# Reordering TensorE's work in the feed-forward and at the start of the second expert stage of a fused transformer block

## The chip, the cores and the metric

One NeuronCore of a Trainium2 chip runs the whole block as one program. Its engines are TensorE (PE), VectorE (DVE), ScalarE (ACT), GpSimd (POOL) and SyncE (SP), which here only issues DMAs. Each has its own stream of instructions, and they meet at semaphores. The metric is the device time of the program in microseconds, the median of the runs shown. Everything is fp32 except for a few bf16 operands in the attention and in the ranks of the experts.

## The reference

Three layers follow each other on x of 2048 rows by 128 columns, with a plain layer norm ahead of each:

```python
x = x + 0.5 * ffn_ref(_layernorm(x), Wr, Wu, Wg, Wd, Wu_s, Wg_s, Wd_s)   # first expert stage
x = x + attn_ref(_layernorm(x), ...)     # 16 heads of 8, window of 125, then a 512 wide gelu MLP
x = x + 0.5 * ffn_ref(_layernorm(x), ...)                                # second expert stage
```

Inside `ffn_ref`, the logits of a row are x @ Wr (8 wide), the probabilities their softmax, and the expert is the largest one. One of seven experts (the eighth adds nothing) computes `(x @ Wu[j]) * silu(x @ Wg[j]) @ Wd[j]`, and its result is scaled by twice the probability. A shared expert of the same shape (128 to 512 to 128) is added for every row. Inside `attn_ref` the MLP is `gelu(h2 @ w1.T + b1) @ w2.T + b2`, scaled by ls2 and added to the rows, where h2 is another layer norm.

## The kernel before

The program is four blocks one after the other, each with its own set of semaphores and with all engines meeting at its end: `moe` for the first expert stage (tag m1), `attention`, `ffn`, and `moe` again for the second expert stage (tag m2). The order of the work on each engine is written out by hand as Python loops. The 2048 rows are 16 tiles of 128, handled in four groups of four tiles (512 rows). Group 3 is the last one to come out of the attention.

**Feed-forward (`ffn`, lines 1267 to 1440).** For each group g TensorE makes four up products of 512 columns (L1418, two instructions each, eight in the rows), ScalarE applies gelu (L1381), and `down(g)` makes sixteen products of 128 columns (L1408, 32 instructions). VectorE adds the result to the rows (L1360). As soon as a group is added, VectorE also makes the layer norm with which the next block begins: `bn_stats` (L661), `bn_aggr` (L664), one add (L666), then a power on GpSimd (L1328), then four `tensor_scalar` that write the normalised rows h (L669). TensorE turns these rows over (`turn`, four transposes, L1397) and ScalarE copies them out (L1374). The norms run in the order group 3 (for the feed-forward itself), 0, 1, 2, so that `turn(1)` turns group 0 and so on. On TensorE the order at the end of one pass of the loop is the turn first and the down products behind it:

```python
                if g >= 2:
                    turn(g - 1)
                if g >= 1:
                    down(g - 1)
            down(NCH - 1)
            turn(NCH - 1)
```

`turn(n)` waits for the rows h of norm n. VectorE can begin norm g + 1 only behind the add of group g, and that waits for `down(g)`. GpSimd works between its powers on the residual (L1333, L1334).

**Second expert stage (`moe` with tag m2, `first` false).** Groups 0 to 2 come in normalised and turned. Group 3 is normalised here (L414 to L425, the power at L320), turned (L557) and copied out by ScalarE (L347). TensorE makes the logits of all groups (`logits(g)`, L564, four products of 8 columns for each group, two instructions each), with groups 0 and 1 ahead of the turn of group 3, and 2 and 3 behind it. From the logits VectorE makes the maximum (L437), the differences (L438, input of the exponentials), and the one-hot table (L450). ScalarE makes the exponentials (L352), whose sum and reciprocal are the probabilities (L453, L454). Those are not read before the results are combined at the end. TensorE ranks the rows (`rank`, L591 and L593, 17 bf16 instructions), and VectorE turns the ranks into the place of each row (L460 to L473, `put_at`) and into the expert of each tile (L475 to L479). With `put_at` GpSimd scatters the 16 tiles to DRAM (L326), SP loads them back sorted (L292), and then 22 tiles of sorted rows run through the experts (L612, L623, L633).

Meanwhile the shared expert runs. Its step k is `pe_up(k)` on TensorE (L121 and L122, two products of 512 columns, two instructions each), `act_silu(k)` on ScalarE (L140) and `dve_mult(k)` on VectorE (L147). There are two buffers, so `pe_up(k)` waits for `dve_mult(k - 2)`. Four steps make a group, then come `pe_down` (L132, 32 instructions) and `dve_add` (L153). In the second stage twelve steps run ahead of the experts (`FRONT_STEPS`) and four behind them. `pe_down(0)` is issued behind `pe_up(5)` and `pe_down(1)` behind `pe_up(9)`. VectorE's order is: logits, one-hot, probabilities, `dve_mult(0)`, places and experts of the tiles, `dve_mult(1)`, and on. Behind `dve_mult(4)` VectorE loads registers and copies expert weights (L496). TensorE's is: logits 0 and 1, turn, logits 2 and 3, `pe_up(0)`, rank, `pe_up(1)`, and on. The first expert tile needs `dve_add(1)` and the first sorted rows. Behind its last silu of the front, ScalarE loads the tiles' experts into registers (L363) and then copies the first turned tile out (L359). The compiler puts a table load on ScalarE ahead of the first function that needs another table.

Of the kernel before, what the change touches and what calls it, by code (L numbers as in the profile page):

```python
# [9 lines left out]
ALU = mybir.AluOpType  # L10
ACT = mybir.ActivationFunctionType
AX = mybir.AxisListType
# [144 lines left out]
BUSY_STACK, BUSY_STEP = 56, 3  # L157
FRONT = 2
FRONT_STEPS = HC * FRONT + 4
BACK = FRONT  # L160


# [20 lines left out]
def moe(nc, C, W, x_sb, z, tag, x_in, x_out):  # L183
# [10 lines left out]
    with ctx:  # L194
        def sb(name, shape, dt=fp32):
            return ctx.enter_context(nc.sbuf_tensor(f"{tag}_{name}", shape, dt))
# [16 lines left out]
        lg = sb("lg", [P, NT, NE])  # L213
        top = sb("top", [P, NT])
        ex = sb("ex", [P, NT, NE])
        prob = C.prob
        onehot = sb("onehot", [P, NT + 1, NE], bf16)
        cnt = sb("cnt", [P, NE, NT])
# [120 lines left out]
        @block.scalar  # L339
        def _(act):  # L340
            if first:
                C.load_consts(act)

            def evac_hT(n):
                g = NORM_FROM + n
                act.wait_ge(s_tr, n + 1)
                act.activation(hT[:, 512 * g:512 * g + 512], [pX, pAT][g % 2][:, :], ACT.Copy).then_inc(s_hT, 1)  # L347

            for n in range(NCH - NORM_FROM):
                evac_hT(n)  # L350
            act.wait_ge(s_ex_in, 1)
            act.activation(ex[:, :, :], lg[:, :, :], ACT.Exp).then_inc(s_ex, 1)  # L352

            for k in range(front_steps):
                shared.act_silu(act, k)

            def evac_xsT(i):
                act.wait_ge(e_tr, i + 1)
                act.activation(xsT[:, i % 2, :], pX[:, 0:P], ACT.Copy).then_inc(e_xsT, 1)  # L359

            regs = [act.alloc_register(f"{tag}_act_expert{i}") for i in range(NS)]
            act.wait_ge(s_eid, 1)
            act.load(regs, eid[0:1, 0:NS])  # L363
            expert = [act.snap(x, donate=True, min_val=0, max_val=NX - 1) for x in regs]

            def copy_down(i):
                if i < 2 and first:
                    act.wait_ge(C.s_w[2], 16 * 3)
                if i >= 2:
                    act.wait_ge(e_dn, i - 1)  # L370
                act.activation(wdn[:, i % 2, :], W.Wd[:, bass.ds(expert[i] * HID, HID)], ACT.Copy  # L371
                               ).then_inc(e_wdn, 1)

            def store_y(i):
                act.wait_ge(e_dn, i + 1)
                if i >= 4:
                    act.wait_ge(s_ys[i % 4], 16 * (i // 4))
                act.activation(ys[:, i % 4, :], pY[i % 2][:, 0:P], ACT.Copy).then_inc(e_y, 1)  # L378

            evac_xsT(0)  # L380
            evac_xsT(1)
            copy_down(0)
            for i in range(NS):
                act.wait_ge(e_up, i + 1)
                if i >= 2:
                    act.wait_ge(e_a, i - 1)
                else:
                    act.wait_ge(shared.a_ready, front_steps)
                act.activation(sg[:, i % 2, :], pG[i % 2][:, :], ACT.Silu).then_inc(e_silu, 1)  # L389
                if i >= 2:  # L390
                    store_y(i - 2)
                if i + 2 < NS:
                    evac_xsT(i + 2)
                if i + 1 < NS:
                    copy_down(i + 1)
            store_y(NS - 2)
            store_y(NS - 1)
            act.wait_ge(e_a, NS)
            for k in range(front_steps, shared.steps):
                shared.act_silu(act, k)  # L400

        @block.vector
        def _(dve):
# [18 lines left out]
            def normalize(g):  # L422
                dve.wait_ge(s_rstd, g - NORM_FROM + 1)
                for t in range(CH * g, CH * g + CH):
                    dve.tensor_scalar(h[:, t, :], x_sb[:, t, :], mv[:, t, 0:1], rstd[:, t:t + 1],  # L425
                                      ALU.subtract, ALU.mult).then_inc(s_h, 1)

            statistics(NORM_FROM)
            for g in range(NORM_FROM, NCH):
                if g + 1 < NCH:  # L430
                    statistics(g + 1)
                normalize(g)


            plog = pR[:, 0:NT * NE].rearrange("p (t e) -> p t e", e=NE)
# [13 lines left out]
            ch.link(dve.tensor_scalar(top[:, :], top[:, :], float(NE), None, ALU.add))  # L449
            dve.tensor_tensor(onehot[:, 0:NT, :], iota, top[:, :].unsqueeze(2).to_broadcast([P, NT, NE]),  # L450
                              ALU.is_equal).then_inc(s_oh, 1)
            dve.wait_ge(s_ex, 1)
            ch.link(dve.tensor_reduce(prob[:, :], ex[:, :, :], AX.X, ALU.add))  # L453
            ch.link(dve.reciprocal(prob[:, :], prob[:, :]))  # L454
            shared.dve_mult(dve, 0)


            ranks = pR[:, 256:256 + (NT + 1) * NE].rearrange("p (t e) -> p t e", e=NE)
# [7 lines left out]
            ch.link(dve.tensor_tensor(base[:, :], ends[:, :], tiles[:, :], ALU.subtract))  # L466
            ch.link(dve.tensor_scalar(base[:, :], base[:, :], float(P), None, ALU.mult))
            ch.link(dve.memset(base[:, NX:NE], float(PAST)))
            ch.link(dve.tensor_tensor(ex[:, :, :], ranks[:, 0:NT, :],
                                      base[:, :].unsqueeze(1).to_broadcast([P, NT, NE]), ALU.add))  # L470
            ch.link(dve.tensor_tensor(ex[:, :, :], ex[:, :, :], onehot[:, 0:NT, :], ALU.mult))
            ch.link(dve.tensor_reduce(slot[:, :], ex[:, :, :], AX.X, ALU.add))
            dve.tensor_copy(put_at[:, :], slot[:, :]).then_inc(s_put_at, 1)  # L473

            ch.link(dve.tensor_tensor(past[:, :, :],  # L475
# [19 lines left out]
                for k, w in enumerate((W.Wg, W.Wu)):  # L495
                    dve.tensor_copy(wup[:, i % 2, k, :], w[:, bass.ds(expert[i] * HID, HID)]).then_inc(e_wup, 1)  # L496

            for k in range(1, front_steps):
                shared.dve_mult(dve, k)
                if k % HC == 2 and k > HC:  # L500
                    shared.dve_add(dve, k // HC - 1)
                if k == HC and not first:
                    load_experts()
                    copy_up(0)
                    copy_up(1)
# [39 lines left out]
        def _(pe):  # L545
# [14 lines left out]
            def logits(g):  # L560
                if g >= NORM_FROM:
                    pe.wait_ge(s_hT, g - NORM_FROM + 1)
                for t in range(CH * g, CH * g + CH):
                    last = pe.matmul(pR[:, NE * t:NE * t + NE], hT[:, P * t:P * t + P], W.Wr[:, :],  # L564
                                     start=True, stop=True)
                if g == NCH - 1:
                    last.then_inc(s_lg, 1)

            if first:
                turn(0)  # L570
                turn(1)
                pe.wait_ge(C.s_w[0], 16)
                logits(0)
                turn(2)
                logits(1)
                turn(3)
            else:
                logits(0)
                logits(1)
                turn(0)  # L580
            logits(2)
            logits(3)
            if first:
                pe.wait_ge(C.s_w[1], 16 * 3)
            shared.pe_up(pe, 0)


            def rank():
# [7 lines left out]
                last.then_inc(s_rank, 1)  # L596

            rank()
            for k in range(1, front_steps):
                shared.pe_up(pe, k)  # L600
                if k % HC == 1 and k > HC:
                    shared.pe_down(pe, k // HC - 1)
# [682 lines left out]
def ffn(nc, C, W, x_sb, z):  # L1285

    ctx = ExitStack()
    with ctx:
        def sb(name, shape, dt=fp32):
            return ctx.enter_context(nc.sbuf_tensor(f"ffn_{name}", shape, dt))  # L1290
# [97 lines left out]
        @block.tensor  # L1388
        def _(pe):
            ident = C.c[:, Consts.IDENT:Consts.IDENT + P]  # L1390

            def turn(n):
                pe.wait_ge(s_h, CH * n + CH)
                if n >= 2:
                    pe.wait_ge(s_hT, n - 1)
                for j in range(CH):
                    last = pe.transpose(pT[n % 2][:, P * j:P * j + P], h[:, CH * norms[n] + j, :], ident)  # L1397
                last.then_inc(s_tr, 1)

            def down(g):  # L1400
                pe.wait_ge(s_g, HC * g + HC)
                if g == 0:
                    pe.wait_ge(s_w, 1)
                if g >= 2:
                    pe.wait_ge(s_add, g - 1)
                for j in range(CH):
                    for c in range(HC):
                        last = pe.matmul(pY[g % 2][:, P * j:P * j + P], fT[:, g % 2, c, P * j:P * j + P],  # L1408
                                         W.w2T[:, c, :], start=c == 0, stop=c == HC - 1)
                last.then_inc(s_dn, 1)  # L1410

            for g in range(NCH):
                if g == NCH - 1:
                    pe.wait_ge(s_hT, 1)
                for c in range(HC):
                    if g >= 1:
                        pe.wait_ge(s_g, HC * (g - 1) + c + 1)
                    pe.matmul(pF[c][:, :], W.w1T[:, P * c:P * c + P], hT[:, 512 * g:512 * g + 512],  # L1418
                              start=True, stop=True).then_inc(s_up, 1)
                    if g == 1 and c == 1:  # L1420
                        turn(0)
                if g >= 2:
                    turn(g - 1)
                if g >= 1:
                    down(g - 1)
            down(NCH - 1)
            turn(NCH - 1)

# [156 lines left out]
```

## Time and profile before

| | us |
|---|---|
| median of 3 runs | 512.32 |
| lowest and highest run | 511.68, 513.82 |
| the profiled execution | 512.82 |
| its span, first to last instruction | 511.0 |
| TensorE busy | 429.0 (84%) |
| VectorE busy | 283.2 (55%) |
| ScalarE busy | 199.5 (39%) |
| GpSimd busy | 165.6 (32%) |
| mean granted clock of TensorE, share of full speed | 0.939 |

The span is 1.8 us shorter than the execution's own time. The rest lies ahead of the first instruction and behind the last. Times in the rows are counted from the start of the span. The feed-forward runs from about 343.0 to 385.1, the second expert stage from 385.5 to 511.0. An idle time in brackets is the time in which the engine did nothing ahead of the row, and behind the arrow stands what it waited for.

### The profile page before, as it was taken

To read this page: it belongs to the slowest core of one execution; us is meant where nothing else is said; L and a number is where in the kernel's file an instruction comes from. 1 tells how busy PE (TensorE), PEld (TensorE's weight loads), DVE (VectorE), ACT (ScalarE), POOL (GpSimd) and SP (SyncE) were. 2 spreads that over 40 slices of the span, in tenths; PEclk is the share of its full clock that TensorE was granted. 3 is DMA by queue.
4 is the path that set the end of the run, shared out by engine and by line. 5 is a ranking of instruction groups with operands and counts; after the bars stand their busy time and mean duration, and the time that the engine had idled before them with its cause. 6 is when DMAs were issued, how large, how long until landed. Compare 5 with 4: busy or idle time off the path is not lost. (4 is left out here: it accounts for less than half of the span.)

```text
span 511.0 us, 12556 instructions
## 1 busy us (share of the span) xinstructions
PE 429.0 (84%) x4859; PEld 316.9 (62%) x4859; DVE 283.2 (55%) x1109; ACT 199.5 (39%) x440; POOL 165.6 (32%) x222
## 2 busy tenths in 40 slices
PE   0986799998997867867988797879777898999995
PEld 0845699994563244534645465545566466999974
DVE  7452346553794777677757677225444542556534
ACT  1220254553200055533646576655213212454530
POOL 4147033333151641452154211005230470233330
PEclk9999799999998988996899899899896998999999
DMA  9995940002705032022003100000000014000023
GB/s 244 161 333 181 268 125 22 28 27 71 198 13 153 2 106 65 5 74 64 4 4 106 36 5 4 4 3 1 0 2 0 27 52 120 17 28 21 27 78 114
DMA packets 42858, 35.68 MB, mean 70 GB/s; under 512 B 4752, under 2 KB 37392, under 8 KB 42704
## 3 DMA queue, kind: packets, MB, share of 16 engines
q1 hardware_dynamic: 40080, 29.42, 22.6%
q0 software_dynamic: 2432, 5.00, 3.0%
q8 instruction: 38, 0.62, 0.5%
q10 hardware_dynamic: 288, 0.47, 0.3%
q14 instruction: 20, 0.16, 0.1%
HBM read 17.34 MB, written 11.05 MB: 56 GB/s over the span
## 5 line engine op out<-in xcount | busy, mean ns | idle before, releaser
L623 PE MATMUL m_bank<-m_xsT,m_expert_up 128*128 128x128 f32 x704 | 89.0, 282 | 0.0
L1086 DVE CUSTOM_DVE_ANT_0 att_shared_sg<-att_scores,masks 128x188 bf16<-128x188 f32 (+1 forms) x256 | 73.9, 345 | 22.6 <-PE att_scores L1206 19.9
L623 PEld LDWEIGHTS m_bank<-m_xsT,m_expert_up 128*128 128x128 f32 x704 | 85.5, 199 | 0.0
L992 ACT ACTIVATE att_shared_aT<-att_turned 128x512 f32<-128x512 f32 (+1 forms) x128 | 67.8, 583 | 40.0 <-PE att_turned L1241 39.7
L169 POOL DMA_INDIRECT m_results<-expert_results,row_of_slot x44 | 42.2, 959 | 84.2 <-ACT expert_results L378 81.5
L518 DVE TENSOR_TENSOR m_aT<-m_bank,m_sg 128x512 f32<-128x512 f32 x44 | 30.4, 691 | 64.1 <-ACT m_sg L389 64.1
L633 PE MATMUL m_bank<-m_expert_down,m_aT 128*128 128x128 f32 x352 | 46.7, 276 | 1.0 <-DVE m_aT L518 1.0
L1258 PE MATMUL att_out<-att_shared_aT,att_v_ones 128*16 128x128 f32 x992 | 43.1, 294 | 3.8 <-issue 1.5
L633 PEld LDWEIGHTS m_bank<-m_expert_down,m_aT 128*128 128x128 f32 x352 | 42.8, 192 | 1.4 <-DVE m_aT L518 1.4
L326 POOL DMA_INDIRECT m_sorted_rows<-h_rows,m_put_at x32 | 31.1, 972 | 37.7 <-DVE m_put_at L473 28.5
L359 ACT ACTIVATE m_xsT<-m_bank 128x128 f32<-128x128 f32 x44 | 12.2, 277 | 66.8 <-PE m_bank L612 65.6
L147 DVE TENSOR_TENSOR m_shared_aT<-m_bank,m_sg 128x512 f32<-128x512 f32 x24 | 16.3, 687 | 32.3 <-ACT m_sg L140 32.3
L140 ACT ACTIVATE m_sg<-m_bank 128x512 f32<-128x512 f32 x24 | 14.3, 597 | 46.2 <-PE m_bank L122 46.2
L925 POOL TENSOR_TENSOR att_rstd<-att_mv,consts 128x4 f32<-128x4 f32 x11 | 11.2, 1015 | 58.5 <-DVE att_mv L1044 58.5
L1258 PEld LDWEIGHTS att_out<-att_shared_aT,att_v_ones 128*16 128x16 f32 x992 | 23.0, 100 | 10.8 <-issue 3.3
L121 PE MATMUL m_bank<-moe_hT,Wg_s 128*128 128x512 f32 x48 | 27.0, 645 | 2.6 <-DVE m_shared_aT L147 2.6
L1206 PE MATMUL att_scores<-att_k_stack,att_q_stack 64*64 64x188 bf16 (+1 forms) x480 | 22.7, 265 | 7.3 <-DVE att_mx L1086 7.0
L389 ACT ACTIVATE m_sg<-m_bank 128x512 f32<-128x512 f32 x44 | 25.9, 590 | 6.6 <-PE m_bank L623 6.6
L371 ACT ACTIVATE m_expert_down<-Wd 128x512 f32 x44 | 27.4, 623 | 0.1
L496 DVE COPY m_expert_up<-Wu 128x512 f32 x44 | 26.5, 601 | 0.0
L132 PEld LDWEIGHTS m_bank<-Wd_s,m_shared_aT 128*128 128x128 f32 x192 | 22.2, 192 | 6.4 <-issue 4.2
L122 PE MATMUL m_bank<-moe_hT,Wu_s 128*128 128x512 f32 x48 | 26.0, 625 | 0.0
(169 smaller groups left out, 728.1 us busy)
## 6 DMA issues: line engine op xcount, KB each, us to landing
att_k_stack<-att_split SPq DMA_DIRECT2D x24, 128.0 KB, 2.5
att_q_stack<-att_split SPq DMA_DIRECT2D x24, 128.0 KB, 2.4
m_sorted_rows<-m_xs SPq DMA_DIRECT2D x2, 1419.0 KB, 17.2
m_xs<-m_sorted_rows SPq DMA_DIRECT2D x4, 516.0 KB, 5.1
m_results<-zeros SPq DMA_DIRECT2D x2, 1024.0 KB, 8.8
z_rows<-m_results SPq DMA_DIRECT2D x8, 256.0 KB, 3.8
Wg<-L_ffn_Wg SPq DMA_DIRECT2D x1, 1792.0 KB, 21.2
Wu<-L_ffn_Wu SPq DMA_DIRECT2D x1, 1792.0 KB, 18.6
```

The costliest lines, as they stand in the source:

```text
L121: pe.matmul(self.pG[k % 2], self.W.Wgs[:, P * j:P * j + P], self.hT[:, self.rows(c)], start=True, stop=True)
L122: pe.matmul(self.pU[k % 2], self.W.Wus[:, P * j:P * j + P], self.hT[:, self.rows(c)], start=True, stop=True).then_inc(self.up_done, 1)
L169: pool.indirect_dma_start(C.y_dram[tag], bass.IndirectOffsetOnAxis(C.row_of[:, i:i + 1], 0), C.ys[:, i % 4, :], None).then_inc(C.y_stored[ ...
L326: pool.indirect_dma_start(C.hs_dram[tag], bass.IndirectOffsetOnAxis(put_at[:, t:t + 1], 0), C.h_numbered[:, t, :], None).then_inc(s_scat, 16)
L371: act.activation(wdn[:, i % 2, :], W.Wd[:, bass.ds(expert[i] * HID, HID)], ACT.Copy).then_inc(e_wdn, 1)
L496: dve.tensor_copy(wup[:, i % 2, k, :], w[:, bass.ds(expert[i] * HID, HID)]).then_inc(e_wup, 1)
L518: dve.tensor_tensor(aT[:, i % 2, :, :], pU[i % 2][:, :].rearrange("p (c r) -> p c r", r=P), sg[:, i % 2, :].rearrange("p (c r) -> p c r", ...
L623: last = pe.matmul(bank_of[i % 2][:, P * c:P * c + P], wup[:, i % 2, k, P * c:P * c + P], xsT[:, i % 2, :], start=True, stop=True)
L633: last = pe.matmul(pY[i % 2][:, 0:P], aT[:, i % 2, c, :], wdn[:, i % 2, P * c:P * c + P], start=c == 0, stop=c == HC - 1)
L992: act.activation(dst, src, ACT.Exp).then_inc(s_exp, 1)
L1086: dve.tensor_tensor_reduce(junk[:, n % 4, keys], pS[bank % 3][:, i, keys], table, 1.0, -3e38, ALU.add, ALU.max, mx[:, t % 4, col:col + 1]) ...
L1258: last = pe.matmul(pO[32 * g:32 * g + 2 * HD, P * b:P * b + P], va[:, (t - s) % 3, 4 * b + g, :], pt[:, (2 * k + r) % 4, i, s, :], start=s ...
```

## The change

In the feed-forward's loop `down(g - 1)` is issued ahead of `turn(g - 1)`. In the second expert stage, TensorE makes logits 2 ahead of the turn, `pe_up(0)` between the turn and logits 3, and `pe_up(1)` ahead of the ranks. VectorE makes `dve_mult(0)` ahead of everything on the logits, `dve_mult(1)` where `dve_mult(0)` stood, and the probabilities behind `dve_mult(6)`. ScalarE makes the exponentials between `act_silu(5)` and `act_silu(6)`. A new small buffer `at` takes the place of `ex` in the computation of the places, because `ex` is now still wanted. The first expert stage keeps its order.

```diff
+EXP_BEHIND = 6
@@ moe, buffers
+        at = sb("at", [P, NT, NE])
@@ moe, scalar
-            act.wait_ge(s_ex_in, 1)
-            act.activation(ex[:, :, :], lg[:, :, :], ACT.Exp).then_inc(s_ex, 1)
-
+            exp_behind = 0 if first else EXP_BEHIND
             for k in range(front_steps):
+                if k == exp_behind:
+                    act.wait_ge(s_ex_in, 1)
+                    act.activation(ex[:, :, :], lg[:, :, :], ACT.Exp).then_inc(s_ex, 1)
                 shared.act_silu(act, k)
@@ moe, vector
+            if not first:
+                shared.dve_mult(dve, 0)
...
-            dve.wait_ge(s_ex, 1)
-            ch.link(dve.tensor_reduce(prob[:, :], ex[:, :, :], AX.X, ALU.add))
-            ch.link(dve.reciprocal(prob[:, :], prob[:, :]))
-            shared.dve_mult(dve, 0)
+            def probabilities():
+                dve.wait_ge(s_ex, 1)
+                ch.link(dve.tensor_reduce(prob[:, :], ex[:, :, :], AX.X, ALU.add))
+                ch.link(dve.reciprocal(prob[:, :], prob[:, :]))
+
+            if first:
+                probabilities()
+            shared.dve_mult(dve, 0 if first else 1)
...
-            for k in range(1, front_steps):
+            for k in range(1 if first else 2, front_steps):
                 shared.dve_mult(dve, k)
+                if k == EXP_BEHIND and not first:
+                    probabilities()
@@ moe, tensor
             else:
                 logits(0)
                 logits(1)
+                logits(2)
                 turn(0)
-            logits(2)
+                shared.pe_up(pe, 0)
+            if first:
+                logits(2)
             logits(3)
...
-            shared.pe_up(pe, 0)
+            shared.pe_up(pe, 0 if first else 1)
...
             rank()
-            for k in range(1, front_steps):
+            for k in range(1 if first else 2, front_steps):
                 shared.pe_up(pe, k)
@@ ffn, tensor
+                if g >= 1:
+                    down(g - 1)
                 if g >= 2:
                     turn(g - 1)
-                if g >= 1:
-                    down(g - 1)
             down(NCH - 1)
             turn(NCH - 1)
```

## Rows read from the trace of the kernel before

**Rows 1.** Chain of waits in order of time (start, length), second expert stage.

```profile
397.38 0.61 ACT m_sg L140
...
398.09 0.69 DVE m_shared_aT L147
...
402.76 1.13 PE m_bank L121 x2
...
404.75 0.86 PE m_bank L121 x2
...
426.26 1.12 ACTq L363
```

**Rows 2.** Timeline of the feed-forward (start, length, engine, line, idle before).

```profile
362.63 0.74 PE L1397 MATMUL ffn_bank<-consts,h_rows 128*128 128x128 f32 x4 [3.14 <-DVE h_rows L669]
...
363.16 5.33 PE L1408 MATMUL ffn_bank<-w2T_sb,ffn_fT 128*128 128x128 f32 x32
...
368.32 3.60 PE L1418 MATMUL ffn_bank<-moe_hT,w1T_sb 128*128 128x512 f32 x8
368.52 0.69 DVE L1360 TENSOR_TENSOR x_rows<-ffn_bank,x_rows 128x512 f32<-128x512 f32 x1 [5.95 <-PE ffn_bank L1408]
...
371.87 3.13 DVE L669 TENSOR_SCALAR h_rows<-x_rows,ffn_mv,ffn_rstd 128x128 f32<-128x128 f32 x4 [1.13 <-POOL ffn_rstd L1328]
...
375.06 0.65 PE L1397 MATMUL ffn_bank<-consts,h_rows 128*128 128x128 f32 x4 [3.14 <-DVE h_rows L669]
...
375.55 7.31 PE L1408 MATMUL ffn_bank<-w2T_sb,ffn_fT 128*128 128x128 f32 x64
...
379.32 0.69 DVE L1360 TENSOR_TENSOR x_rows<-ffn_bank,x_rows 128x512 f32<-128x512 f32 x1 [4.32 <-PE ffn_bank L1408]
...
384.54 0.60 ACT L1374 ACTIVATE moe_hT<-ffn_bank 128x512 f32<-128x512 f32 x1 [8.19 <-PE ffn_bank L1397]
```

**Rows 3.** Timeline of the second expert stage, from its first logits to its places.

```profile
385.50 2.23 PE L564 MATMUL m_bank<-Wr,moe_hT 128*128 128x8 f32 x16 [1.00 <-PEq L1288]
...
389.41 1.12 PE L557 MATMUL m_bank<-consts,h_rows 128*128 128x128 f32 x4 [1.68 <-DVE h_rows L425]
...
390.32 3.42 PE L564 MATMUL m_bank<-Wr,moe_hT 128*128 128x8 f32 x16
...
393.78 0.29 DVE L437 TENSOR_REDUCE m_top<-m_bank 128x16 f32<-128x128 f32 x1 [4.42 <-PE m_bank L564]
...
395.55 0.29 DVE L450 TENSOR_TENSOR m_onehot<-consts,m_top 128x128 bf16<-128x128 f32 x1
...
396.07 0.25 DVE L454 RECIPROCAL prob<-prob 128x16 f32<-128x16 f32 x1
...
397.24 0.70 PE L593 MATMUL m_bank<-m_onehot,ones 128*128 128x128 bf16 x16
...
401.24 0.17 DVE L473 CAST m_put_at<-m_slot 128x16 uint32<-128x16 f32 x1
```

**Rows 4.** Windows: busy time of each engine (count), granted clock, DMA share, GB/s.

```profile
387.00:397.20 10.20, 8.52 (x29) 6.17 (x29) 3.46 (x14) 3.47 (x4) 1.01 (x1) 0.50 0.01 2
428.00:431.30 3.30, 3.30 (x17) 3.30 (x17) 0.00 (x0) 0.79 (x2) 0.38 (x2) 0.50 0.60 142
```

**Rows 5.** Timeline, GpSimd's first copy out of the sorted rows.

```profile
425.48 0.18 POOL L331 COPY row_of_slot<-m_xs 128x2 uint32<-128x2 uint32 x1 [3.65 <-DMA m_xs<-m_sorted_rows]
```

**Rows 6.** Timeline of ScalarE: table loads, the exponentials, and the seventh shared silu.

```profile
178.65 1.28 ACT L992 ACT_TABLE_LOAD   x1
179.95 0.66 ACT L992 ACTIVATE att_shared_aT<-att_turned 128x256 f32<-128x256 f32 x2
...
394.43 0.31 ACT L352 ACTIVATE m_ex<-m_lg 128x128 f32<-128x128 f32 x1 [1.97 <-DVE m_lg L438]
394.75 1.28 ACT L140 ACT_TABLE_LOAD   x1
...
413.51 0.60 ACT L140 ACTIVATE m_sg<-m_bank 128x512 f32<-128x512 f32 x1 [4.69 <-PE m_bank L122]
```

More of the change, by code:

```diff
@@ L468, in _ @@
             ch.link(dve.memset(base[:, NX:NE], float(PAST)))
-            ch.link(dve.tensor_tensor(ex[:, :, :], ranks[:, 0:NT, :],
+            ch.link(dve.tensor_tensor(at[:, :, :], ranks[:, 0:NT, :],
                                       base[:, :].unsqueeze(1).to_broadcast([P, NT, NE]), ALU.add))
-            ch.link(dve.tensor_tensor(ex[:, :, :], ex[:, :, :], onehot[:, 0:NT, :], ALU.mult))
-            ch.link(dve.tensor_reduce(slot[:, :], ex[:, :, :], AX.X, ALU.add))
+            ch.link(dve.tensor_tensor(at[:, :, :], at[:, :, :], onehot[:, 0:NT, :], ALU.mult))
+            ch.link(dve.tensor_reduce(slot[:, :], at[:, :, :], AX.X, ALU.add))
             dve.tensor_copy(put_at[:, :], slot[:, :]).then_inc(s_put_at, 1)
```

## The prediction

> **What bounds the kernel now.** I read the page first. It has TensorE busy for 84% of the span, so I ask where it is not busy, or busy at the low clock, in the two stretches that the diff touches. Then I read the chain that ended last, in order of time. It goes back only to the barrier at 385.5, and from there it is nearly all TensorE. Its pieces on other engines lie between 397.4 and 402.8 and just behind 426 [rows 1]. Last come the timelines of the two stretches and the windows with the granted clock.
>
> In the feed-forward the reader is to see that a ring of work, not one engine, sets the time [rows 2]. TensorE waits 3.14 us for the rows h ahead of the first turn, twice (362.63 and 375.06). The down products stand in its queue behind the turn, though nothing that they need is late. VectorE in turn can't add a group and start the next norm before its down products are done. It waits 5.95 us at 368.52 and 4.32 us at 379.32. Each group so pays down, add, norm, turn one after the other. One of the two down groups behind a wait also ran slow. The one at 363.16 took 5.33 us, where two at 375.55 took 7.31 together, 3.65 each.
>
> In the second expert stage [rows 3] TensorE waits 1.68 us for the rows of group 3 and then works at a granted clock of 0.50, its 1.2 GHz level, from 387.0 to 397.2 [rows 4]. Before the clock fell it had done only transposes and logits with waits between. It made 3.42 us of logits at the low level without a rise, and the clock came back near the end of `pe_up(0)`. That step took from 393.78, where the logits were done, to 397.38, where its silu began, so 3.60 us. VectorE's chain (mult 0 at 398.09, the places, the experts, mult 1) then holds `pe_up(3)` until 402.76 [rows 1]. From there TensorE has no gap until the front ends.
>
> **Part 1, the feed-forward.** No instruction is added. Down 1 can start when TensorE fell idle, 362.63 - 3.14 = 359.5, and without the idle stretch I give it the fast 3.65. It ends at 363.1, where rows h of the running norm were ready at 362.6, so VectorE is free and add 1 starts at 363.15 in place of 368.52. From add 1 to the next turn's rows it took 375.06 - 368.52 = 6.54, of which the four writes of h are 3.13 at 371.87, beside GpSimd's residual. That work keeps its place beside them, so I keep the 6.54, and h is ready at 369.7. TensorE meanwhile does turn 1 (0.7, to 363.8), the up products (3.60, to 367.4), and down 2 (3.65, to 371.05), with no wait. Turn 2 now stands behind down 2, and its rows have been ready for over 1 us. Add 2 starts at 371.1 in place of 379.32. Down 3 ends at 371.05 + 0.65 + 3.65 = 375.4, just ahead of the last rows h. From add 2 to the last copy it took 384.54 - 379.32 = 5.22, and the copy 0.60, so the block ends at 376.9 in place of 385.14. That is **8.2 us**. What is moved past what: the turns and ScalarE's copies of them, which nobody reads before the next block. They are due at about 364 and 372 and cost nothing. If VectorE's norm were to take longer than the products between (7.95), turn 2 would wait again and down 3 behind it. The bounds are the two waits alone, 6.3, and 8.2 with another 1 us if the last wait closes too, 9.2. I take 8.2, since each of its terms is a row.
>
> **Part 2, the start of the second expert stage** (in times of the trace before, to be shifted by part 1). Eight instructions of logits 2 move into the wait of 1.68. They cost half of 2.23, so 1.1, at the high clock, or half of 3.42, so 1.7, at the low one. That just fits, so the turn stays at 389.41 to 390.5. Then comes `pe_up(0)`, 3.60 at the low clock, to 394.1, and logits 3. The logits are done at 395.25 if the clock is back by then (1.1), at 395.8 if not (1.7). So the one-hot chain starts at least 1.5 us later than in the trace before (393.78), and the table is ready 2.06 later (395.84 - 393.78), at 397.35. VectorE has done mult 0 in its wait by then. TensorE's `pe_up(1)` takes 1.8 at the high clock (half of the 3.60 for four up products, rows 2), to 397.05. Silu and mult 1 take 0.65 and 0.7, to 398.4. The rank (0.70 and its first product, 0.8, rows 3) runs beside them, 397.4 to 398.2. VectorE's places start at 398.4 in place of 398.78, 0.4 earlier. From there to the release of TensorE it took 402.76 - 398.78 = 3.98, now with mult 2 in the place of mult 1. So TensorE is released at 402.4, but one step further on, at `pe_up(4)`, which started at 404.75. Less 0.3 for the first product behind a wait (1.13 against 0.86, rows 1) this is 2.05 us.
>
> Who is late next: the sorted rows. They hang on `put_at` [rows 3], which comes only 0.4 earlier. The first loaded rows were there at 425.48 [rows 5], now 425.1, and turned some 0.4 later, at 425.5. ScalarE was ready for them at 426.26 + 1.12 = 427.4 [rows 1], now 425.35. GpSimd's sixteen scatters and SP's four loads are unchanged and bind by a hair, so the experts start 427.4 - 425.5 = **1.9 us** earlier.
>
> The probabilities (one reduction and one reciprocal, 395.84 to 396.32, 0.5 us, rows 3) leave VectorE's early chain, where they lay in its wait for silu 0, so nothing is gained. Behind mult 6 they push the add and mult 7, for which `pe_up(9)` waits. I put 0.1 on it, within 0 and 0.5. It is covered here by the sorted rows and counts nothing in the sum. The exponentials go where ScalarE waited 4.69 us behind silu 5, during `pe_down(0)` [rows 6]. Two table loads of 1.28 and 0.31 of exponentials are 2.9, so the cover holds with 1.8 to spare. In exchange the load of the silu table lies in the early wait. The experts' stage and the tail are moved whole. The first expert stage keeps its order, and `at` in the place of `ex` costs nothing.
>
> A load was followed by its function 0.02 us behind it (178.65 + 1.28, then 179.95), and the load at 394.75 began 0.01 behind the exponentials [rows 6]. So I take 1.28 for a switch. The most that rows leave room for is the time from that load to the next silu, 397.38 - 394.75 = 2.63, as that silu waited for TensorE too. The pair would then take 2 x 2.63 + 0.31 = 5.6, and silu 6 would be 0.9 late. The Trainium skill, in ScalarE: Activation LUTs, section What ACT_TABLE_LOAD costs, speaks for that end: it counts 1.38 us of drain on top of the load for every switch, 2.66 in all. The pair of rows at 178.65, where the function follows at once, does not show the drain.
>
> Bounds of part 2: with `pe_up(0)` wholly at the high clock everything behind it is 1.8 earlier, a gain of 3.7. If the clock stays low through `pe_up(1)`, logits 3 end at 395.8, `pe_up(1)` at 399.4, and mult 1 at 400.75, so the places are 2.0 later and the sorted rows then bind, a loss of 0.4. I take the middle, as in the trace the clock came back around the end of one full step.
>
> **The sum.** 8.2 + 1.9 = 10.1 off the profiled execution's 512.8 is 502.7. That execution is 0.5 above the median of the runs (512.32), and 502.2 is what I give.
>
> **The rivals.**
> 1. *The low clock eats part 2.* It stays low through `pe_up(1)`, since logits do not raise it: 502.2 + 1.9 + 0.4 = 504.5. For it: 3.42 us of logits left it low. Against it: one step was enough. 0.15.
> 2. *The experts start at the high clock.* They began with 3.3 us at 0.50 [rows 4], at half speed, so worth 1.65, and in moving the stage this may go: 500.5. For it: one of the two equal waits in the feed-forward left the products behind it slow and the other did not. Against it: the gap ahead of the experts stays. 0.2.
> 3. *The feed-forward is bound by VectorE and GpSimd.* Only the two waits go, 6.3 in place of 8.2: 504.1. It needs norm 2 to be slower than the 6.54 it took. 0.08.
> 4. *A table switch takes up to 2.63*, silu 6 is late by 0.9, and `pe_up(8)` waits for its product: 503.1. Against it: the load at 178.65. 0.06. This is the end that the Trainium skill's page speaks for.
> 5. *Slower.* Place: TensorE's front of the second expert stage. With logits between the steps and a longer stretch of light work ahead of them, the clock does not rise until the experts. Each of `pe_up(2)` to `pe_up(11)` then costs 1.8 more, each of two down groups 1.7 (5.33 against 3.65), and with the 2.3 of rival 1 that is 23.7: 526. It decides if the clock isn't back by the end of `pe_down(0)`, when 2.3 + 7.2 + 1.7 = 11.2 has eaten the 10.1. Against it: after `pe_up(0)` the steps are dense, as before. 0.02.
> 6. *Part 1 does not do what it says*, as the down products wait for something else (gelu, the bank's add): 502.2 + 8.2 = 510.4. Against it: behind the turn at 362.63 they started at once. 0.02.
>
> The forecast itself has 0.47.
>
> **How the numbers follow.** The likeliest case gives 502.2. Below it lies rival 2, with half of the 1.8 of an early clock 499.7. Above it rivals 1, 3 and 4 reach 504.5, and with 0.3 for their bounds 504.8. Rivals 5 and 6 and pairs of the others stay outside. 0.5% is 2.6 us, about what a measurement of this kernel can tell from no change, so faster is all below 509.8: 0.96. Rival 6 is at 510.4, 0.02 for no change, and rival 5 is 0.02 for slower.
>
> **What would show it.** Part 1: no idle ahead of the turns at L1397 except the last, four down groups of 3.6 to 3.7 each, adds at about 363.2 and 371.1, and the last copy ending at 376.9. Part 2: three groups of logits in one run, a silu table load alone behind ScalarE's copy, the places 0.4 earlier than before counted from the stage's start, `pe_up(4)` waiting for mult 2, two loads and the exponentials within ScalarE's wait of 4.7, and the first expert product about 1.9 earlier. A wait of turn 2 for rows h would speak for rival 3, a wait ahead of `pe_up(8)` for rival 4, and a granted clock of 0.50 through `pe_up(1)` for rival 1. The forecast is wrong if the feed-forward block shortens by less than 7 us, or the expert stage is not at least 1 us shorter.

## The result, and the profile after

The changed kernel took 499.57 us in the median of 4 runs (497.68 to 501.37), the kernel before 513.07 beside it (511.68 to 514.2). The ratio is 0.9712, with a 95% interval of 0.967 to 0.9755. A second job of 6 runs gave 0.9737 (0.9697 to 0.9777). The forecast had said faster, by 10.1 us. The medians differ by 13.5 us and the two profiled executions by 14.4. 499.57 lies 0.13 under the range's low end of 499.7, where the four runs themselves spread over 3.7. The profiled execution took 498.4, with a span of 496.6.

The lines up to L153 keep their numbers in the changed kernel, and the others named here are higher by 2 to 14. First the feed-forward, in the timeline of the changed kernel. Its first product is at 341.95, at 343.03 in the kernel before.

```profile
358.23 3.73 PE L1422 MATMUL ffn_bank<-w2T_sb,ffn_fT 128*128 128x128 f32 x32
...
361.80 0.60 PE L1411 MATMUL ffn_bank<-consts,h_rows 128*128 128x128 f32 x4
362.00 0.69 DVE L1374 TENSOR_TENSOR x_rows<-ffn_bank,x_rows 128x512 f32<-128x512 f32 x1 [0.52 <-PE ffn_bank L1422]
...
369.25 0.60 PE L1411 MATMUL ffn_bank<-consts,h_rows 128*128 128x128 f32 x4
369.45 0.69 DVE L1374 TENSOR_TENSOR x_rows<-ffn_bank,x_rows 128x512 f32<-128x512 f32 x1 [0.95 <-PE ffn_bank L1422]
...
373.97 0.66 PE L1411 MATMUL ffn_bank<-consts,h_rows 128*128 128x128 f32 x4 [0.55 <-DVE h_rows L683]
374.67 0.60 ACT L1388 ACTIVATE moe_hT<-ffn_bank 128x512 f32<-128x512 f32 x1 [4.18 <-PE ffn_bank L1411]
```

Both turns at L1411 that had a wait of 3.14 us [rows 2] now have none, and the down group that took 5.33 takes 3.73. VectorE's waits for the down products fell from 5.95 and 4.32 to 0.52 and 0.95. Of the three turns shown only the last still waits, 0.55. From the first product to the first logits of the next stage it is 33.68 us in place of 42.47.

The start of the second expert stage, in the timeline of the changed kernel:

```profile
375.63 2.82 PE L575 MATMUL m_bank<-Wr,moe_hT 128*128 128x8 f32 x24 [1.00 <-PEq L1302]
...
379.54 1.11 PE L568 MATMUL m_bank<-consts,h_rows 128*128 128x128 f32 x4 [1.09 <-DVE h_rows L428]
...
383.08 0.95 PE L575 MATMUL m_bank<-Wr,moe_hT 128*128 128x8 f32 x8
...
386.52 0.69 DVE L147 TENSOR_TENSOR m_shared_aT<-m_bank,m_sg 128x512 f32<-128x512 f32 x1
386.63 0.23 PE L605 MATMUL m_bank<-m_onehot,before 128*128 128x136 bf16 x1 [0.77 <-DVE m_onehot L455]
...
390.00 0.17 DVE L482 CAST m_put_at<-m_slot 128x16 uint32<-128x16 f32 x1
...
391.52 1.13 PE L121 MATMUL m_bank<-moe_hT,Wg_s 128*128 128x512 f32 x2 [0.58 <-DVE m_shared_aT L147]
...
414.27 0.30 PE L626 MATMUL m_bank<-consts,m_xs 128*128 128x128 f32 x1 [1.55 <-DMA m_xs<-m_sorted_rows]
414.61 0.28 ACT L362 ACTIVATE m_xsT<-m_bank 128x128 f32<-128x128 f32 x1 [1.25 <-PE m_bank L626]
...
415.11 3.74 PE L637 MATMUL m_bank<-m_xsT,m_expert_up 128*128 128x128 f32 x32
```

Three groups of logits run in one stretch, logits 3 stand behind `pe_up(0)`, and the release of `pe_up(4)` is at 391.52. Counted from the stage's first logits, `put_at` is at 14.37 (15.74 before, rows 3) and the first expert product at 39.48 (427.92 - 385.50 = 42.42 before). What ends the wait ahead of the experts is now the DMA of the sorted rows. The chain of waits has the length of `pe_up(0)`:

```profile
380.65 1.71 PE m_bank L121 x2
382.36 0.90 PE m_bank L122 x2
```

It is 2.61 us, its first half at the low clock and its second at the high one. The windows of the changed kernel (columns as in rows 4) show the clock in `pe_up(0)` and at the experts' start:

```profile
379.00:382.20 3.20, 2.66 (x7) 1.63 (x8) 0.48 (x2) 1.49 (x2) 0.00 (x0) 0.50 0.00 0
...
415.10:418.40 3.30, 3.30 (x31) 3.30 (x31) 0.68 (x2) 1.39 (x3) 0.38 (x2) 1.00 1.09 297
```

The stretch at 1.2 GHz is about 3.4 us, in place of over 10. The experts start at 2.4 GHz and run 31 of TensorE's instructions in 3.3 us, where the kernel before ran 17 [rows 4].

Stage by stage (from the first product of one stage to that of the next, the tail to the end of the span; the two kernels' first profiles), this is where the time went:

| stage | before | after | gain |
|---|---|---|---|
| feed-forward | 42.47 | 33.68 | 8.79 |
| front of the second expert stage | 42.42 | 39.48 | 2.94 |
| 22 expert tiles | 63.56 | 61.93 | 1.63 |
| tail | 19.5 | 19.5 | 0.0 |

They sum to 13.4. The remaining 1.1 between the two spans lies ahead of the feed-forward, in code that is the same. The feed-forward began between 341.8 and 345.3 in the profiles of this study, whatever the kernel, so a difference of up to 3.5 us between two executions says nothing of the change, and the experiments are read by their stages.

### The profile page after: what moved, and what is told of

It reads as the page before. It is cut to its first block and busy times, and to the rows that moved or that the text cites. A ratio compares the mean times of both kernels' runs of the same rounds, so it can differ in the third digit from the quotient of the medians.

```text
span 496.6 us, 12557 instructions
## 1 busy us (share of the span) xinstructions
PE 423.4 (85%) x4859; PEld 311.9 (63%) x4859; DVE 282.6 (57%) x1109; ACT 200.9 (40%) x441; POOL 165.6 (33%) x222
## 5 line engine op out<-in xcount | busy, mean ns | idle before, releaser
L637 PE MATMUL m_bank<-m_xsT,m_expert_up 128*128 128x128 f32 x704 | 86.5, 277 | 0.0
L637 PEld LDWEIGHTS m_bank<-m_xsT,m_expert_up 128*128 128x128 f32 x704 | 83.1, 194 | 0.0
L1272 PEld LDWEIGHTS att_out<-att_shared_aT,att_v_ones 128*16 128x16 f32 x992 | 23.0, 100 | 10.5 <-issue 2.4
```

Of the source, the lines that this page charges most:

```text
L637: last = pe.matmul(bank_of[i % 2][:, P * c:P * c + P], wup[:, i % 2, k, P * c:P * c + P], xsT[:, i % 2, :], start=True, stop=True)
L1272: last = pe.matmul(pO[32 * g:32 * g + 2 * HD, P * b:P * b + P], va[:, (t - s) % 3, 4 * b + g, :], pt[:, (2 * k + r) % 4, i, s, :], start=s ...
```

## The experiments

`b1_before_look`, `b2_before_look`, `p1_again_look`, `x1_exp_early`, `x7_exp_uncovered`, `y0_up0_behind_logits` and `k2_fill_between` are one execution each.

**Each part alone.** `p1_ffn_only` is the kernel before with this edit:

```diff
+                if g >= 1:
+                    down(g - 1)
                 if g >= 2:
                     turn(g - 1)
-                if g >= 1:
-                    down(g - 1)
```

> Part 1 alone, the second expert stage as before. Theory A (the parts add, the feed-forward is worth its own profile's 8.8 us): 8.8 us below the kernel before, ratio 0.983, the feed-forward from its first product to its last copy in 33.3 us. Rival B (the two parts need each other, as the clock in the expert stage's front depends on the work ahead of it): the feed-forward is as short, but the front gives some of it back, total gain 7 or less.

Measured: 503.49 us, ratio 0.9817 (0.977 to 0.9865), so 9.4 us off 513.96 by the ratio (10.5 between the medians). The feed-forward was 33.67 us, 8.8 shorter, and the front 42.45 as before, so A held and B fell. But the experts' stage, of which neither spoke, was 61.93 and not 63.56, and its windows show why:

```profile
419.60:422.90 3.30, 3.30 (x31) 3.30 (x31) 0.69 (x2) 1.39 (x3) 0.38 (x2) 1.00 0.52 140
```

`p2_front_only` is the changed kernel with the feed-forward's edit undone, as above with the signs turned.

> Part 2 alone, the feed-forward as before. Theory A: from the stage's first logits to the first expert product 39.6 to 40.7 us in place of 42.4, with 1.9 to 3.1 us off the whole, ratio 0.994 to 0.996. Theory C (the gain above the forecast is the clock's luck): the place at which the clock comes back lies elsewhere in this profile, and the front's length follows it. Rival B: no gain without part 1, ratio 1.00.

Measured: 510.5 us, ratio 0.9927 (0.9897 to 0.9957), so 3.7 us by the ratio. The front took 40.40 us, a gain of 2.02, and the experts 61.94. A held for the front, and so did what C says of it: its length followed the clock. The whole gained more than A's 3.1, as the experts' stage was 1.6 shorter too. Its windows show `pe_up(0)` wholly at the low clock, and the experts at the high one:

```profile
387.45:394.15 6.70, 6.58 (x20) 4.41 (x20) 1.11 (x4) 1.88 (x2) 0.98 (x1) 0.50 0.00 0
426.15:429.45 3.30, 3.30 (x31) 3.30 (x31) 0.70 (x2) 1.39 (x3) 0.38 (x2) 1.00 1.04 286
```

The ratios multiply to 0.9745, beside 0.9737 for both parts, so that the measurement can't tell them from independent. The stages can: each part alone takes the slow start of the experts away, 1.63, which together they can do only once, and the front gains 0.9 more with both than with part 2 alone.

**The changed kernel again.** `a0_after_again` has no edit.

> The changed kernel again. Theory C: ratio 0.967 to 0.978, while the granted clock in pe_up(0) and at the first expert products differs from the first profile (cold through all of pe_up(0), or 0.50 at the experts' start, or both), and the front is then up to 1 us and the experts' stage 1.6 us longer. Rival D (the denser order holds the clock up at both places every time): both places as in the first profile, front 39.6 us, no 0.50 at the experts' start.

Measured: 500.51 us, ratio 0.9737. The stages were 33.67, 39.54, 61.94 and 19.5, and the windows of `a0_after_again` again show the short low stretch and the fast start:

```profile
382.10:385.30 3.20, 2.73 (x7) 1.70 (x8) 0.42 (x2) 1.56 (x2) 0.00 (x0) 0.50 0.00 0
418.20:421.50 3.30, 3.30 (x31) 3.30 (x31) 0.68 (x2) 1.39 (x3) 0.38 (x2) 1.00 1.06 289
```

So D held and C fell in this profile.

**The kernel before, twice more, and part 1 again.** No edits.

> The kernel before, unchanged, a second profile. Theory G (the first profile had a slow start of the experts by chance, which the other profiles do not share): experts' stage 61.9 us in place of 63.56, the front 42.4 to 42.5, the feed-forward 42.5 or, with both or none of its down groups slow, 44 or 40.7. Rival H (the kernel before starts its experts at 0.50 every time, and the change takes that away): 63.56 again.

> The kernel before, a third profile; as for the second: G 61.9 us for the experts' stage, H 63.56.

> Part 1 alone, a second profile, with the front of the kernel before behind the short feed-forward. G: experts' stage 61.9 and the front 41.5 to 43.5, by the place where the clock comes back; H: 63.56. The feed-forward 33.7 in any case, as it has no waits in which the clock could fall.

Measured: `b1_before_look` had stages of 42.46, 42.43, 63.56 and 19.5, `b2_before_look` 42.45, 42.42, 63.56 and 19.5. The windows of `b1_before_look`:

```profile
387.30:397.50 10.20, 8.50 (x30) 6.16 (x30) 3.50 (x14) 3.47 (x4) 1.01 (x1) 0.50 0.01 2
428.35:431.65 3.30, 3.30 (x17) 3.30 (x17) 0.00 (x0) 0.80 (x2) 0.39 (x2) 0.50 0.58 143
```

and those of `b2_before_look`:

```profile
388.75:398.85 10.10, 8.41 (x28) 6.08 (x28) 3.44 (x14) 3.47 (x4) 1.01 (x1) 0.50 0.01 2
429.65:432.95 3.30, 3.30 (x17) 3.30 (x17) 0.00 (x0) 0.80 (x2) 0.38 (x2) 0.50 0.59 157
```

So for the kernel before H held and G fell. It starts its experts at 0.50 in each of three executions, and the same down group of its feed-forward is the slow one each time (5.33 to 5.34 us). `p1_again_look` had 33.67, 42.43, 61.94 and 19.5, as `p1_ffn_only` had. The 63.56 that its expectation gave to H did not come: the new order of the feed-forward alone takes the slow start away, with the front of the kernel before behind it.

The stages of these pairs and threes of profiles repeat within 0.1 us, so the low clock there goes with the order of the work. One profile shows that chance is not out. `s14_two_more` (below) has the order of the changed kernel up to its twelfth shared step. Yet its feed-forward took 34.82 us, where every other one of this order and without added products took 33.7. Its low stretches at the head of the feed-forward and in the front are twice as long as in the changed kernel, in the windows of `s14_two_more`:

```profile
344.00:350.60 6.60, 6.04 (x7) 2.53 (x8) 5.00 (x14) 3.20 (x4) 4.31 (x5) 0.50 0.00 1
381.50:388.10 6.60, 6.11 (x18) 3.94 (x18) 1.11 (x4) 2.12 (x3) 0.59 (x1) 0.50 0.00 0
```

Its `pe_up(0)` was wholly at 0.50, and `put_at` came at 15.20 in the stage and not at 14.37. So the short low stretch of the changed kernel is likely, not certain.

**Putting the exponentials off.** `x1_exp_early` makes them behind silu 0:

```diff
-            exp_behind = 0 if first else EXP_BEHIND
+            exp_behind = 0 if first else 1
```

> The changed kernel with the exponentials between silu 0 and silu 1 in place of behind silu 5; the probabilities stay behind mult 6. Theory A (putting them off pays, as the table loads then leave the early chain): the exponentials wait for the differences of the logits, the silu table is loaded again behind them, silu 1 is 0.9 us late, and with it mult 1, the places, the sorted rows and the experts: stage time of the first expert product 0.7 to 0.9 us later than in the changed kernel at the same clock. Rival I (it is hidden anyway, and the exponentials needn't have been put off): within 0.2 us.

Measured: the first expert product came at 40.22 in the stage, 0.74 later than in the changed kernel, with the same low stretch in `pe_up(0)`. `put_at` was 0.66 later. A held, I fell. What neither theory had: the experts' stage was 63.56, slow again. The gap on TensorE from the last shared product to the first expert product was 2.47 us, 2.39 in the changed kernel. The clock fell 0.7 us behind the first expert product, where in the kernel before it fell right at it. The window of `x1_exp_early`:

```profile
419.10:422.30 3.20, 3.20 (x17) 3.20 (x16) 0.32 (x1) 0.81 (x2) 0.19 (x1) 0.50 0.85 233
```

`x7_exp_uncovered` makes them one step later, where no down group covers them, and the probabilities behind mult 7:

```diff
-            exp_behind = 0 if first else EXP_BEHIND
+            exp_behind = 0 if first else 7
...
-                if k == EXP_BEHIND and not first:
+                if k == 7 and not first:
```

> The exponentials one step later, between silu 6 and silu 7, where ScalarE waits only 1.12 us and no down group covers it; the probabilities behind mult 7. Theory A (a switch costs its load of 1.28 and nothing more): from silu 6's end to silu 7's start 2.9 us, silu 7 about 1.8 us late, and pe_up(9) waits some 1.6 us for mult 7. Rival E (a switch costs up to 2.63, with the drain that the Trainium skill tells of): 5.6 us from the one silu to the other, pe_up(9) waits some 4.3 us. The experts' start: the sorted rows bind with about 1.5 us to spare on TensorE, so A gives under 0.5 us to the whole, E 2 to 3 us.

ScalarE's timeline in `x7_exp_uncovered`:

```profile
404.52 1.28 ACT L357 ACT_TABLE_LOAD   x1
405.82 0.31 ACT L357 ACTIVATE m_ex<-m_lg 128x128 f32<-128x128 f32 x1
406.14 1.28 ACT L140 ACT_TABLE_LOAD   x1
407.44 1.09 ACT L140 ACTIVATE m_sg<-m_bank 128x512 f32<-128x512 f32 x2
```

From the end of silu 6 (404.51) to the start of silu 7 it is 2.93 us, and this time the next silu had its input and started 0.02 behind the load. So here a switch costs its load of 1.28 and no drain. The 1.38 us that the Trainium skill adds (ScalarE: Activation LUTs, What ACT_TABLE_LOAD costs) do not show here. `pe_up(9)` waited 1.51, as A had it. But A had most of this hidden, and the experts started at 41.12, 1.64 later. TensorE's timeline in `x7_exp_uncovered` says by what:

```profile
419.61 0.28 ACT L362 ACTIVATE m_xsT<-m_bank 128x128 f32<-128x128 f32 x1 [1.17 <-issue]
...
419.94 0.33 PE L626 MATMUL m_bank<-consts,m_xs 128*128 128x128 f32 x1 [1.51 <-ACT m_xsT L362]
```

TensorE's 1.55 us of waiting for the sorted rows was no slack. ScalarE loads registers between its last silu and the copy, which takes the 1.17 us of the first row. In the changed kernel its last silu ended at 413.36, so it was ready at 414.53, less than 0.1 ahead of the first turned tile (414.57). Here the last silu came 1.73 later in the stage, and the experts 1.64 later.

In the changed kernel the exponentials lie where this costs nothing, with the timeline of ScalarE:

```profile
395.87 1.28 ACT L357 ACT_TABLE_LOAD   x1
...
397.17 0.31 ACT L357 ACTIVATE m_ex<-m_lg 128x128 f32<-128x128 f32 x1
...
397.50 1.28 ACT L140 ACT_TABLE_LOAD   x1
...
400.55 0.60 ACT L140 ACTIVATE m_sg<-m_bank 128x512 f32<-128x512 f32 x1 [1.77 <-PE m_bank L122]
```

Of the 4.69 us of waiting [rows 6], 1.77 are left.

**The shared step between the turn and logits 3.** `y0_up0_behind_logits` keeps logits 2 ahead and the exponentials late, and puts the steps back:

```diff
                 turn(0)
-                shared.pe_up(pe, 0)
             if first:
                 logits(2)
             logits(3)
+            if not first:
+                shared.pe_up(pe, 0)
...
-            shared.pe_up(pe, 0 if first else 1)
+            if first:
+                shared.pe_up(pe, 0)
```

and VectorE's mults by one step likewise.

> Part 2 without its moved shared step: pe_up(0) behind logits 3 and mult 0 behind the one-hot table, pe_up(1) behind the ranks; logits 2 ahead of the turn and the exponentials put off stay. Theory A (one more step ahead of the places is what pays): the places come earlier or at the same time as in the changed kernel, but TensorE is released one step short, so that the experts' start is bound by ScalarE behind the last silu again and lies 0.5 to 1.2 us later than in the changed kernel (stage time 40.0 to 40.7 in place of 39.5). Rival F (the sorted rows bind, so an earlier put_at pays more): the experts start 0.5 us or more earlier than in the changed kernel.

Measured: the experts started at 41.73, 2.25 later than in the changed kernel and 0.7 earlier than in the kernel before. ScalarE's copy ended TensorE's wait again (1.49), so A had the mechanism. But A wanted the places no later than in the changed kernel, and `put_at` came at 15.01, 0.64 later. The size is also more than it said, and the clock is in it. The window of `y0_up0_behind_logits`:

```profile
382.20:392.30 10.10, 8.86 (x35) 5.67 (x36) 3.85 (x14) 2.48 (x3) 0.00 (x0) 0.50 0.01 2
```

TensorE waited 0.69 for ScalarE's copy ahead of logits 3, and these 8 instructions came ahead of the step. The low clock then lasted over 10 us as before, and reached into `pe_up(1)`. TensorE was released 0.64 later (16.53 in the stage against 15.89), and one step short. A step takes 1.72, so the two make 2.36 of which 2.25 show. How much of the 0.64 is the clock was not separated, nor what logits 2 ahead and the late exponentials each bring to the 0.7 over the kernel before.

**Filling the waits.** `k1_busy_fill` and `k2_fill_between` add throw-away products to the changed kernel, and the output does not depend on them:

```diff
                 logits(2)
+                keep_busy(pe, C, pG[1][:, :], 4)
                 turn(0)
...
+            if not first:
+                keep_busy(pe, C, pAT[:, :], 6)
             pe.wait_ge(shared.added, FRONT)
```

> The changed kernel with throw-away bf16 products where TensorE waits: 4 between logits 2 and the turn, 6 ahead of the first expert's transpose, each about 0.22 us at the high clock. If the low clock costs the front what I read from its rows (0.8 us of pe_up(0) and some of the turn), and if the fill is enough to hold it up, the front is 0.8 to 1.8 us shorter than the changed kernel's and the experts never start at 0.50: ratio 0.967. If the fill is not enough, or the sorted rows bind alone, the same as the changed kernel within 0.3 us.

```diff
-                logits(0)
-                logits(1)
-                logits(2)
+                for g in range(3):
+                    keep_busy(pe, C, pG[1][:, :], 2 - g // 2)
+                    logits(g)
                 turn(0)
@@ ffn
             turn(NCH - 1)
+            keep_busy(pe, C, pF[0][:, :], 4)
```

> The changed kernel with throw-away products spread over the light work: 4 behind the feed-forward's last turn, 2, 2 and 1 ahead of logits 0, 1 and 2. If the clock falls because transposes and logits with waits between them are too little work, these 9 products (0.22 us each) hold it at 1.00 through pe_up(0), which then takes 1.8 us in place of 2.6, and the experts start 1 to 1.3 us earlier. If they are still too little, a stretch of 0.50 shows as before and the stage is 0 to 0.3 us longer.

Measured: `k1_busy_fill` 499.74 us, ratio 0.9745 (0.9704 to 0.9786), with stages of 33.67, 39.63, 61.94 and 19.5, so nothing gained. `k2_fill_between` (499.98) had 34.38 and 38.99: the front 0.5 shorter, the meeting at the end of the feed-forward 0.7 later, as TensorE came to it late. The window of `k2_fill_between` still shows a low stretch:

```profile
380.40:383.60 3.20, 3.20 (x10) 2.19 (x10) 0.60 (x3) 1.37 (x2) 0.00 (x0) 0.50 0.00 0
```

The fill was too little to hold the clock, as its expectation allowed.

**Two more steps ahead of the experts.** `s14_two_more`:

```diff
-FRONT_STEPS = HC * FRONT + 4
+FRONT_STEPS = HC * FRONT + 6
...
-                if k % HC == 1 and k > HC:
+                if k % HC == 1 and HC < k < HC * (FRONT + 1):
                     shared.pe_down(pe, k // HC - 1)
...
-                if k % HC == 1:
+                if k == HC * NCH - 2:
                     pe.wait_ge(e_y, NS)
...
-                if k == HC * NCH - 3:
+                if k == HC * NCH - 2:
                     combine(0)
```

> The changed kernel with 14 shared steps ahead of the experts in place of 12, and 2 behind them in place of 4. If TensorE's 1.55 us of waiting for the sorted rows is free, these two steps (3.44 us) cost only 1.9 us there and save 3.44 in the tail: 1.5 us below the changed kernel, ratio 0.970 to 0.971. If the tail is bound by the results that come back from DRAM, the saving there is less than 3.44 and the whole within 0.5 us of the changed kernel.

Measured: 502.04 us, ratio 0.9739 (0.9696 to 0.9781), no gain on the changed kernel. The profiled execution is the slowest of the six (503.92). Its front was 4.2 us longer in place of 1.9, and the tail 2.4 shorter in place of 3.44. Of the 4.2, 0.84 is TensorE's later release at `pe_up(4)` (16.73 in the stage against 15.89), behind the low stretch that was twice as long. The other 3.3 are nearly the whole 3.44 of the two steps, so that this order would lose about 1 us without the long stretch too. In the tail VectorE waited for the results and TensorE for VectorE, in the timeline of `s14_two_more`:

```profile
491.14 2.19 DVE L537 SCALAR_TENSOR_TENSOR x_rows<-z_rows,prob,x_rows 128x128 f32<-128x128 f32 x8 [2.90 <-DMA z_rows<-m_results]
...
494.63 3.81 PE L132 MATMUL m_bank<-Wd_s,m_shared_aT 128*128 128x128 f32 x32 [2.50 <-DVE m_shared_aT L147]
```

The changed kernel waits 1.20 and 1.46 there. So the four steps behind the experts cover the way of the results through DRAM, and the 1.55 ahead of the experts was not free, as `x7_exp_uncovered` showed.

## Why the prediction was right and wrong

*Part 1, the ring in the feed-forward*: right. Both waits of 3.14 went, each of VectorE's adds came as early as down, turn and up products let it, and the slow down group became a fast one. Rivals 3 and 6 are out. Its size was 8.8 and not 8.2. The term that was mis-sized is the 7.95 us from add 1 to add 2. I added the turn, the up products and the down group as single rows (0.7, 3.60, 3.65), but rows of consecutive groups overlap by some 0.15 to 0.2. From 362.00 to 369.45 it was 7.45.

*Part 2, the start of the expert stage*: the working was right to 0.1 for the case it chose. With `pe_up(0)` wholly at 1.2 GHz, as in `p2_front_only`, the front gained 2.02, and I had 1.9. In the changed kernel the clock came back in the middle of that step. It took 2.61 and not 3.60, and with `put_at` 1.4 earlier in place of 0.4 the gain was 2.94. This lies within the bound that I gave (3.7), but I took the long step as the likeliest. It does occur with this order, as `s14_two_more` shows, but not in the other profiles that have the new order in both stages. The sorted rows are late next, as said, with ScalarE level with them.

*Rival 2, the experts' start*: this is the step that failed, and the largest term of the miss. The sum kept the slow start of the experts, and I gave 0.2 to the case that they start at 2.4 GHz, with the argument that the gap ahead of them stays. The gap did stay (2.29 us from the last shared product to the first expert product before, 2.39 after), and the clock was high all the same, worth 1.63. Three profiles of the kernel before have it low. The nine profiles of kernels with the changed feed-forward other than `x1_exp_early`, and that of part 2 alone, have it high. Only the order with the exponentials behind silu 0 had it low again. So I read as a matter of the gap, or of luck, what goes with the order of the work ahead.

*The sum*: 8.2 + 1.9 = 10.1 was forecast. The stages gave 8.79 + 2.94 + 1.63 = 13.4. Of the difference 0.6 is the overlap, 1.0 the clock in `pe_up(0)`, and 1.6 the clock at the experts. Without any one of the three the time would lie inside the range, and it lies outside by 0.13 only, so which side of the edge it fell on is luck. The base was also low: over more runs the kernel before has 513 to 514, not 512.32, so that off the median measured beside it 13.4 gives 499.7.

*Rivals 1 and 5* did not occur: the low clock of the changed kernel ended in `pe_up(0)`, not behind it. *Rival 4* is out by `x7_exp_uncovered`. The probabilities behind mult 6 cost TensorE 0.05 and not 0.1: from `pe_up(9)`'s first product to `pe_down(1)` it is 1.77 us in the changed kernel, and 1.72 in the kernel before.

What stays open: why a gap of 2.3 to 2.5 us ahead of the experts leaves the clock high in one order and low in another (`p1_ffn_only` has it high with 2.31, the kernel before low with 2.29). The profiles show that it goes with the order, and no run here explains it. Nor does one explain why the low stretches of `s14_two_more` were twice as long.

## What to carry to other kernels

When an engine waits at the head of its queue, look for work behind it that is ready. Here two exchanged lines were worth more than everything else, since the late work fed the next turn of the ring, and the wait was paid once for each group. Before calling a low clock chance, profile the kernel before two or three times: if its stretches stand at the same place in the stage, they go with the order, and a change in order ahead of them may take them away or bring them back. A few profiles that agree don't make it certain, as one here departed, and its code up to that place was the same. An engine's wait is slack only if no other engine arrives at the same moment, so follow the second latest arrival too.

## What the runs showed of the hardware

The granted clock of TensorE fell at the same stage times in repeated executions (1.5 us into the expert stage in three of the kernel before, 3.3 us in two of the changed one), although the stage itself began up to 3 us apart. In `s14_two_more`, with the same code up to there, it fell 2.0 us in, and the stretch lasted over 6.6 us in place of 3.4. Logits of 8 columns and transposes kept TensorE occupied, and the clock did not rise in them: in the kernel before 3.42 us of logits ran at the low level. Nine throw-away products of 512 bf16 columns among them, in `k2_fill_between`, did not hold it up either. A switch of ScalarE's table took its load of 1.28 us and 0.01 to 0.02 on either side in `x7_exp_uncovered`, where the next function's input was already there.
